# Weight slots of a seven-product matmul turned by five instead of six, and an earlier fetch and summing at the end

### What does this kernel compute?

```python
y = irfft(rfft(u, n) * rfft(K, n), n)[..., :L] + D[0] * u       # causal convolution, length 4096
x = layernorm(x + y)
W_eff = (U_top * s_head) @ Vh_top + (U_tail * S_tail) @ Vh_tail + delta   # delta: rank 4
x = layernorm(x + x @ W_eff.T + bias)
```

### Which lines change?

The slot of a21 becomes fixed (slot 5) and the five others turn. The blocks are loaded in the order a11, a22, a21, a12 instead of a11, a22, a12, a21: a21 now waits for M6 of the step before, and a12, which takes the slot that a22 had, for its M4 and W7. At the end, the first 16 of the 24 chunks are fetched back ahead of the last write of the first group's result, during step 63; the last 8 follow M7. The last two chunks (30, 31) are no longer added to the running sum by VectorE: TensorE adds them with 16 bf16 matmuls of one column to the 8 f32 ones. Two transposes now stand before those, and the squares of chunk 30 are added ahead of the last two result halves.

```diff
 def slots(J):
-    return dict(zip(("a11", "w1", "w2", "a12", "a21", "a22"), [(i + J) % 6 for i in range(6)]))
+    t = dict(zip(("a11", "w1", "w2", "a12", "a22"), [(i + J) % 5 for i in range(5)]))
+    t["a21"] = 5
+    return t
...
-        for b in ("a11", "a22", "a12", "a21"):
+        for b in ("a11", "a22", "a21", "a12"):
...
+    onb = sb("onb", 128, 2, BF16)
...
+    TB = [0, 1, 4, 5, 6, 7]
...
-            for b in ("a11", "a22", "a12", "a21"):
+            for b in ("a11", "a22", "a21", "a12"):
                 if J and b == "a11":
                     g.wait_ge(pP, pp(J - 1, M1))
                 elif J and b == "a22":
                     g.wait_ge(dW, dw(J - 1, W5))
-                elif J and b == "a12":
+                elif J and b == "a21":
                     g.wait_ge(pP, pp(J - 1, M6))
                 elif J:
                     g.wait_ge(pP, pp(J - 1, M4))
...
+        def back(i):
+            if i == 0:
+                for k in range(4):
+                    s.wait_ge(sYs[k], 128 + 96)
+            s.wait_ge(pP, pp(63, (M1, M6, M7)[i]))
+            for k in [k for k in range(NCH) if k % 16 < 12][8 * i:8 * i + 8]:
+                s.dma_start(out=yfin(k), in_=YD1[k, :, :]).then_inc(sYr[i], 16)
...
                     for k in (2 * j, 2 * j + 1):
+                        if k == 31:
+                            back(0)
+                            back(1)
                         s.wait_ge(dO, k + 1)
...
-                    if p and j == 15 and n % 2:
+                    if p and j == 15:
                         break
...
-        for i in range(4):
-            s.wait_ge(sYs[i], 128 + 96)
-        for i, m in enumerate((M1, M6, M7)):
-            s.wait_ge(pP, pp(63, m))
-            for k in [k for k in range(NCH) if k % 16 < 12][8 * i:8 * i + 8]:
-                s.dma_start(out=yfin(k), in_=YD1[k, :, :]).then_inc(sYr[i], 16)
+        back(2)
...
-                m = t.matmul(bank(i % 6)[:, 128 * j:128 * j + 128],
+                m = t.matmul(bank(TB[i % 6])[:, 128 * j:128 * j + 128],
                              yfin(4 * f + j)[:, q * 128:q * 128 + 128], Ib[:, :], start=True, stop=True)
             m.then_inc(pF, 1)
-        t.wait_ge(dAs, 64)
+        t.wait_ge(dAs, 62)
         for q in range(8):
-            m = t.matmul(bank(6)[:, q:q + 1], accs[1][:, q * 128:q * 128 + 128], onesd[:, 0:1],
-                         start=True, stop=True)
-        m.then_inc(pSt, 1)
-        t.wait_ge(dE2, e2(1, 15, Y_12))
+            sl = slice(q * 128, q * 128 + 128)
+            t.matmul(bank(2)[:, q:q + 1], accs[1][:, sl], onesd[:, 0:1], start=(q == 0), stop=False,
+                     skip_group_check=True)
         t.wait_ge(sYr[0], 128)
         turn(0)
         turn(1)
+        t.wait_ge(dE2, e2(1, 15, Y_12))
+        for q in range(8):
+            sl = slice(q * 128, q * 128 + 128)
+            t.matmul(bank(2)[:, q:q + 1], ydst(1, 30)[:, sl], onb[:, 0:1], start=False, stop=False,
+                     skip_group_check=True)
+            m = t.matmul(bank(2)[:, q:q + 1], ydst(1, 31)[:, sl], onb[:, 0:1], start=False, stop=True,
+                         skip_group_check=True)
+        m.then_inc(pSt, 1)
         t.wait_ge(dAq, 64)
...
                 if j < 15:
                     w_1(J + 1)
+                else:
+                    y_square(30)
                 y_free(nb)
                 v.wait_ge(pP, pp(J, M7))
...
             y_12(15)
-            y_sum(30)
-            y_square(30)
-            y_sum(31)
             y_square(31)
+            if p == 0:
+                y_sum(30)
+                y_sum(31)
```

More of the change, by code:

```diff
@@ L49 @@
     "kvs", "qz", "br", "ww1", "ww2", "ws", "wsi", "a1", "a2", "x", "b1", "b2", "y", "ty", "X", "tx", "Y",
-    "wt2", "wt3", "vrb", "repb", "sk", "ql", "nmb", "idb", "onb", "mub",
+    "wt2", "wt3", "vrb", "repb", "sk", "ql", "nmb", "idb", "onb", "onh", "mub",
     "sl0", "sl1", "sl2", "sl3", "Fr", "Fi", "pA", "pB", "pC", "pD", "sAB", "sCD", "s1", "s2", "er",
@@ L792, in tensor_program @@
         turn(1)
+        t.wait_ge(dE2, e2(1, 15, Y_12))
[6 more added lines that the diff above has]
+        m.then_inc(pSt, 1)
         t.wait_ge(dAq, 64)
         for q in range(8):
-            m = t.matmul(bank(7)[:, q:q + 1], accq[1][:, q * 128:q * 128 + 128], onesd[:, 0:1],
+            m = t.matmul(bank(3)[:, q:q + 1], accq[1][:, q * 128:q * 128 + 128], onesd[:, 0:1],
                          start=True, stop=True)
@@ L968, in vector_kernel_gen @@
         v.tensor_copy(onesd[:, :], C("ON")).then_inc(kDV, 1)
+        v.tensor_copy(onb[:, :], C("ON")[:, 0:2]).then_inc(kDV, 1)
         v.tensor_copy(mu[:, :], cst[:, CST["mu1"][0]:CST["mu1"][0] + 6]).then_inc(kDV, 1)
@@ L1306, in vector_program @@
             y_12(15)
-            y_sum(30)
-            y_square(30)
-            y_sum(31)
             y_square(31)
+            if p == 0:
+                y_sum(30)
+                y_sum(31)
         v.wait_ge(pSt, 5)
-        v.tensor_copy(st[:, 0:8], bank(6)[:, 0:8]).then_inc(dSt, 1)
+        v.tensor_copy(st[:, 0:8], bank(2)[:, 0:8]).then_inc(dSt, 1)
         v.wait_ge(dSt, 6)
@@ L1317, in vector_program @@
         v.wait_ge(pSt, 6)
-        v.tensor_tensor(st[:, 16:24], bank(7)[:, 0:8], st[:, 8:16], OP.subtract).then_inc(dSt, 1)
+        v.tensor_tensor(st[:, 16:24], bank(3)[:, 0:8], st[:, 8:16], OP.subtract).then_inc(dSt, 1)
         v.wait_ge(aL, 4)
@@ L1327, in vector_program @@
                 v.wait_ge(sOt[q % 4], 64 * (q // 4))
-            v.tensor_scalar(fstg[q % 4][:, f * 512:f * 512 + 512], bank(i % 6), st[:, 32 + q:33 + q],
+            v.tensor_scalar(fstg[q % 4][:, f * 512:f * 512 + 512], bank(TB[i % 6]), st[:, 32 + q:33 + q],
                             st[:, 40 + q:41 + q], OP.mult, OP.add).then_inc(dF, 1)
@@ L1511, in scalar_program @@
                 s.wait_ge(sOt[q % 4], 64 * (q // 4))
-            s.activation(fstg[q % 4][:, f * 512:f * 512 + 512], bank(i % 6), AF.Identity,
+            s.activation(fstg[q % 4][:, f * 512:f * 512 + 512], bank(TB[i % 6]), AF.Identity,
                          bias=st[:, 40 + q:41 + q], scale=st[:, 32 + q:33 + q]).then_inc(aF, 1)
```

### What did one profiled run look like?

One profiled execution on the slowest core, in us unless ns is written; L12 is line 12 of the kernel. 1 busy time (PEld: TensorE's weight loads), 2 busy tenths in 40 slices (PEclk: granted clock), 3 DMA queues, 4 the chain that ended last, 5 costly groups with the idle time before them and its releaser, 6 DMA issues.

```text
span 2026.0 us, 25138 instructions; the slowest of 8 cores (2009.3 to 2026.0 us)
## 1 busy us (share of the span) xinstructions
PE 1890.2 (93%) x8748; PEld 864.6 (43%) x8748; DVE 1266.6 (63%) x1430; ACT 391.5 (19%) x536; POOL 169.2 (8%) x324
## 2 busy tenths in 40 slices
PE   3899999999999999999999899999998999999973
PEld 3433344444444444444443344444443444444442
DVE  5137966544467666666627966544468878888763
ACT  3133322111111111111132332111111111111113
POOL 3000000000001111111010001000000000000000
PEclk8799999999999999999999999999999999999987
DMA  9233355554465766666484344555556777787669
GB/s 175 35 74 136 57 92 90 89 89 84 84 115 97 142 137 137 138 139 138 92 140 156 53 84 84 86 88 89 89 112 147 182 179 181 186 186 157 158 207 307
DMA packets 92080, 253.71 MB, mean 125 GB/s; under 512 B 10771, under 2 KB 11285, under 8 KB 91825
## 3 DMA queue, kind: packets, MB, share of 16 engines
q0 software_dynamic: 46080, 151.02, 44.6%
q1 hardware_dynamic: 45718, 100.05, 14.3%
q10 hardware_dynamic: 160, 1.05, 0.2%
HBM read 337.83 MB, written 65.24 MB: 199 GB/s over the span
## 4 chain that ended last, share of the span: by engine, by line
PE 68%; DVE 13%; DMA 9%; issue 6%; ACT 1%; SPq 1%; DVEq 0%; POOL 0%; ACTq 0%; POOLq 0%
PE ps L674 58%; DMA W<-U 7%; DVE W L1059 2%; DVE Cr L1055 1%; DVE A L1048 1%; DVE B L1048 1%; PE ps L632 1%; DMA OUT<-B 1%; DVE B L1055 1%; PE ps L642 1%; DVE A L1218 1%; PE ps L666 1%; DVE A L1249 1%; PE ps L634 1%; PE ps L637 1%
## 5 line engine op out<-in xcount | busy, mean ns | idle before, releaser
L674 PE MATMUL ps<-Cr,W 128*128 128x512 bf16 x3072 | 696.6, 380 | 2.3 <-DVE Cr L1055 1.7
L674 PE MATMUL ps<-B,W 128*128 128x512 bf16 x2048 | 464.0, 382 | 27.5 <-DVE cc L1267 12.3
L674 PE MATMUL ps<-A,W 128*128 128x512 bf16 x2048 | 459.3, 379 | 9.4 <-DVE A L1055 3.7
L1059 DVE TENSOR_TENSOR W<-W 128x2048 bf16<-128x2048 bf16 x320 | 390.8, 1221 | 120.0 <-DMA W<-U 93.3
L674 PEld LDWEIGHTS ps<-Cr,W 128*128 128x128 bf16 x3072 | 300.6, 98 | 367.9 <-issue 8.4
L674 PEld LDWEIGHTS ps<-B,W 128*128 128x128 bf16 x2048 | 199.4, 98 | 280.0 <-issue 49.9
L674 PEld LDWEIGHTS ps<-A,W 128*128 128x128 bf16 x2048 | 199.6, 98 | 254.3 <-issue 16.2
L363 POOL DMA_DIRECT2D W<-V x128 | 67.7, 531 | 941.2 <-PE ps L674 673.5
L363 POOL DMA_DIRECT2D W<-U x128 | 67.5, 529 | 761.1 <-PE ps L674 471.3
L1104 DVE TENSOR_TENSOR cc<-cc,ps 128x512 f32<-128x512 f32 x32 | 22.0, 687 | 131.7 <-PE ps L674 131.7
L1486 ACT ACTIVATE A<-A 128x1024 f32<-128x1024 bf16 x32 | 33.8, 1057 | 277.8 <-DVE A L1296 218.5
(11 more groups left out here) (345 smaller groups left out, 1609.0 us busy)
## 6 DMA issues: line engine op xcount, KB each, us to landing
W<-V POOLq DMA_DIRECT2D x128, 512.0 KB, 7.2
W<-U POOLq DMA_DIRECT2D x128, 512.0 KB, 8.0
OUT<-A SPq DMA_DIRECT2D x32, 512.0 KB, 5.2
OUT<-B SPq DMA_DIRECT2D x32, 512.0 KB, 16.2
A<-u POOLq DMA_DIRECT2D x32, 256.0 KB, 27.4
XD<-A SPq DMA_DIRECT2D x32, 256.0 KB, 2.0
B<-XD SPq DMA_DIRECT2D x32, 256.0 KB, 3.9
B<-u POOLq DMA_DIRECT2D x32, 256.0 KB, 10.2
```

What stands on the lines that cost most here:

```text
L674: m = t.matmul(b, W[:, slot * 2048 + i * 128:slot * 2048 + i * 128 + 128], mov(i), start=(first and i == 0), stop=(last and low is None an ...
L1059: v.tensor_tensor(wsl(out), wsl(a), wsl(b), op).then_inc(dW, 1)
```

### How long did it take before?

| quantity | value |
|---|---|
| time, median of 3 runs | 2028.96 us (2023.82 to 2181.12) |
| profiled execution: its own time / its span | 2027.59 us / 2026.0 us |
| spans of the eight cores | 2009.3 to 2026.0 us |
| PE busy | 1890.2 us (93%) |
| DVE busy | 1266.6 us (63%) |
| PE busy in 1530 to 1945 us (U for p = 1) | 394.44 of 415 us |
| PE busy in 1945 to 2026 us (the end) | 37.64 of 81 us |
| data moved in 1945 to 2026 us | 292 GB/s |

### Did it help?

Run time went down by 1.6%.

The changed kernel takes 1993.7 us (median of 4 runs, 1992.86 to 1995.29) against 2028.27 us. The ratio is 0.9837, 95% interval 0.982 to 0.9854, so by the ratio some 33 us are gone. All eight cores end between 1985.6 and 1993.7 us; before they spread from 2009.3 to 2026.0 us.

The account below looks back on a forecast made before the run. The prediction took TensorE, busy 93% of the span, as the bound, so only its gaps could be won back: 2029 - 16 (product with U, second token group) - 8 (end) = 2005 us, range 1995 to 2021.

Parts of the forecast that it names:

- both places of the gain: TensorE's gaps in the product with U for the second token group, and the end of the kernel.
- a21 lands 3 to 4 us earlier: Product with U, second token group: loaded second, a21 has one 512 KB block fewer ahead and lands 3 to 4 us earlier.
- It is issued 1.2 us sooner: Same product's weight loads: with a21 second in the order, its load is issued 1.2 us sooner.
- I take 16 of the 25.3 us as won: Same product: of TensorE's 13.0 us waiting for weight sums and 12.3 us for line 1267, 16 us are won.
- the other products are bound by TensorE and stay: Products other than that with U for the second token group: already bound by TensorE, so their time does not change.
- at the end about 8 us: Kernel end: earlier statistics, first output 4 us sooner, transposes' last chunk wait gone; the whole block shifts by about 8 us.
- loads land together and W5 is late: Three blocks share bandwidth, a12's delay stops W5, step 63's fetch delays weights and writes: about 2037 us; no separate chance.

### Why was the prediction right in its direction and short by a quarter?

The forecast was 2005 us with a range of 1995 to 2021; measured were 1993.7 us, 1.3 us below that range, and 33 us of gain instead of 24. The direction and both places of the gain were right; the size of one term was not.

**The main cause: a21 moved from third to second in the load queue.** In the product with U for the second token group the kernel before was not paced by TensorE but by a loop: W2 and W6, VectorE's other work up to W5 and W7, the issue of three loads, the landing of a21 as the last of them, and W2 again. It took 26.69 us in a step read from the chain of waits, where a step's products need 25.04; the cores ran at 25.75 to 26.77 us per step in the mean. With the load order alone changed (no new slots, nothing at the end) every core took 25.04 or 25.05 us per step and the kernel 2004.8 us against 2029.4, ratio 0.988 (0.9864 to 0.9895). With the slots alone changed and the old order it took 2032.2 us, ratio 1.0016.

**Step "a21 lands 3 to 4 us earlier": right.** From its issue to W2 passed 12.1 us as third block and 8.2 us as second, with the same two waits ahead of the issue (M4 and W7). "It is issued 1.2 us sooner" was true of the diff and played no part: without the slot that allows it the gain was the same. One thing feeds back: once VectorE is ahead, W5 ends earlier and a22 leaves earlier too (3.7 us ahead of a21 in that run, 1.7 us before), so that less is ahead of a21 still. How much of the 3.9 us is the order itself and how much this was not separated. The Trainium skill, page "DMA: Bandwidth & Descriptors", section "Two DMAs through the same engine are not ordered", says that within one queue of one engine descriptors start in order; the traces fit that, the third block being ready 11.3 to 12.1 us after its issue and the second by 8.2 us. By the fit that the Trainium skill gives on the same page, section "Anatomy of one DMA — SWDGE (gpsimd) path", a further 512 KB costs an estimated 1.2 us; here it was up to 3.9 us, with f32 turned into bf16 on the way, and the measurement decides.

**Step "I take 16 of the 25.3 us as won": this is what failed.** It was the term of the sum that was too small. The waits of TensorE in the trace of the slowest core (13.0 us for weight sums, 12.3 us for the first assembly step) were cut by a third without a reason from the rows. Once the loop is shorter than TensorE's 25.04 us, all of the loop's excess goes, not a share. The slowest core's steps 48 to 63 fell from 402.1 us (1527.7 to 1929.8) to 377.3 us (1523.2 to 1900.5), 24.8 us where 16 were taken. The right question was whether the loop comes below the products' time: 26.69 - 3.9 = 22.8 us does, with 2 us to spare.

**The slowest core counts.** The loop hit the cores unevenly: their spans spread over 16.7 us before and over 8.1 us after. The mean span fell by 27.5 us, the slowest by 32.3 us. A forecast from the slowest core's rows has to take the whole of its excess.

**Step "the other products are bound by TensorE and stay": right.** The steps of the product with U for the first token group took 25.0 us before and after, apart from the first (27.6 and 27.8 us on core 5) and the second (26.6 before, 25.0 after): an error of 1 to 2 us.

**Step "at the end about 8 us": right in size for the mean, its reasons only half.** I had the statistics start without waiting for VectorE and the fetched chunks be there in time. The end part fell by 6.8 us in the mean of the cores (by 3.0 from the slowest core before to the slowest after); early fetch and sums alone took 7.5 us off the time. The first piece left 9.5 us after the products' last matmul (1931.34 less 1921.80) instead of 16.0 us (1968.13 less 1952.09), a gain of 6.5 us where I wrote 4. The transposes' wait for chunks did not vanish: 4.10 us of it stayed, until 12.7 us after the last product's matmul instead of 20.3. The runs show that the fetch is what the gain hangs on: with it and the old sums the end part was 90.0 us; with the new sums and the late fetch it was 96.7, no better than before (96.3). Kernels with the early fetch had 89.6 to 90.0 us, those without it 94.7 to 98.8. What the new sums add to the early fetch is not settled: 0.4 us by the end part, 3.7 us by the ratios with and without them (0.9837 and 0.9855), whose intervals overlap.

**The way to a loss, "loads land together and W5 is late": did not happen.** a12, now last, is needed first by W5; no wait of TensorE for weight sums over 1.4 us is left in the whole span.

Open: on the cores shown, the writing after the last wait took 59.2 us instead of 53.6. It was not tried what sets that; cores in step as such did not lengthen the end part (89.6 against 90.0 us in the mean).

### What carries over to other kernels?

Look for closed loops of an engine and its loads in the chain of waits: if one turn is longer than TensorE's work of a step, each step pays the difference, though TensorE shows 93% busy and only small waits. Then order the loads of one queue by when each is needed (here a21 2 products into the step, a12 five), before thinking about slots; one swapped pair was worth 24 us of 2029. At the end of a kernel, start what can be fetched during the last step; earlier arithmetic brought nothing here while the data behind it was late.

### What did the runs show of the hardware?

**The same f32 statistics matmuls took 3.54 us before and 1.84 us after.** The windows (us, busy time of each engine, granted clock PEclk, DMA share, GB/s) before, for the last product and for the first statistics:

```profile
1948.00:1951.90 3.90, 3.90 (x20) 1.78 (x19) 3.70 (x5) 0.54 (x1) 0.00 (x0) 1.00 0.28 108
1957.20:1960.80 3.60, 3.53 (x16) 3.48 (x16) 1.23 (x1) 0.00 (x0) 0.00 (x0) 0.50 0.99 312
```

and after:

```profile
1917.00:1921.50 4.50, 4.50 (x22) 2.05 (x21) 3.35 (x5) 1.06 (x1) 0.00 (x0) 1.00 1.10 298
1922.00:1923.90 1.90, 1.90 (x21) 1.88 (x20) 1.43 (x3) 0.32 (x1) 0.00 (x0) 1.00 0.79 262
```

Before, TensorE had stood idle for 4.80 us and the granted clock was 0.50 (1.2 GHz); after, the matmuls follow the products at once and run at 1.00 (2.4 GHz). Moving them there halved them. The second group after the change (2.94 us, at 1926.17) came 1.47 us of idle time later and ran at a mean granted clock of 0.61. The Trainium skill, page "TensorE: Matmul & The Clock Gate", section "Part 1: The HAM clock gate", gives 1.2 GHz for the idle engine; the row of 0.50 agrees.

**GpSimd once issued late in both kernels.** In one step near the end all three loads left together, with the idle time put down to issue. Before:

```profile
1837.98 1.58 POOL L363 DMA_DIRECT2D W<-U  x3 [12.89 <-issue]
```

and after:

```profile
1814.04 1.59 POOL L368 DMA_DIRECT2D W<-U  x3 [9.05 <-issue]
```

Before, in the loop, that step took 29.3 us on core 5 (28.4 to 29.3 on all cores) and TensorE waited 3.12 us for a weight sum; after, the step took 25.0 us, because the loads had slack. What holds GpSimd up there no row shows.
